# Hinge sums added to the copied attention scores by VectorE, and a new deal of TensorE's jobs

### Which function is being tuned?

```python
def _cope(q, sim, pos_emb):
    G = jax.nn.sigmoid(sim)
    P = jnp.flip(jnp.cumsum(jnp.flip(G, axis=-1), axis=-1), axis=-1)
    P = jnp.minimum(P, T_MAX - 1)                       # T_MAX = 64
    P_floor = jnp.floor(P)
    ...
    w = P - P_floor
    return w * E_ceil + (1.0 - w) * E_floor             # E = q @ pos_emb
...
sim = jnp.einsum('bid,bjd->bij', q, k) * scale
sim = sim + _cope(q, sim, pos_emb)
attn = jax.nn.softmax(sim, axis=-1)
out = jnp.einsum('bij,bjd->bid', attn, v)
```

### Which lines change?

The identity products go, and with them PE's wait for the hinge sums. In their place DVE adds `f` to the first 160 columns of `sx`, two instructions for each tile of queries, before it takes the maxima. ScalarE's wait before it writes a new `f` goes by these additions. The jobs of the slots are dealt out anew: `q` 1 and `kt` from slot 1 to slot 0; the `Y` jobs and the first four `gate` jobs in turns, two by two; two of the six `P` jobs from slot 5 to slot 4, and `V` 1 from slot 3 to slot 5, between the other `P` jobs.

```diff
             if t == 0:
-                jobs += [("bc", i - 1, 1, "act"), ("q", i + 2, 0, "act")]
+                jobs += [("bc", i - 1, 1, "act"), ("q", i + 2, 0, "act"), ("q", i + 2, 1, "act"), ("kt", i + 2, 0, "act")]
             elif t == 1:
-                jobs += [("q", i + 2, 1, "act"), ("kt", i + 2, 0, "act")]
-                jobs += [("Y", i + 1, x, "act") for x in range(6)] + [("gate", i + 2, x, "act") for x in range(4)]
+                for x in (0, 2, 4):
+                    jobs += [("Y", i + 1, x, "act"), ("Y", i + 1, x + 1, "act")]
+                    jobs += [("gate", i + 2, x, "act"), ("gate", i + 2, x + 1, "act")] if x < 4 else []
             elif t == 2:
                 jobs += [("key", i + 2, h, "act") for h in range(2)]
             elif t == 3:
-                jobs += [("V", i + 2, h, "act") for h in range(2)] + [("out", i - 1, x, "act") for x in (2, 3)]
+                jobs += [("V", i + 2, 0, "act")] + [("out", i - 1, x, "act") for x in (2, 3)]
             elif t == 4:
-                jobs += [("bc", i, 0, "act")] + [("gate", i + 2, x, "act") for x in (4, 5)]
+                jobs += [("bc", i, 0, "act")] + [("gate", i + 2, x, "act") for x in (4, 5)] + [("P", i + 2, x, "act") for x in (0, 1)]
             elif t == 5:
-                jobs += [("P", i + 2, x, "act") for x in range(6)]
+                jobs += [("P", i + 2, x, "act") for x in (2, 3)] + [("V", i + 2, 1, "act")] + [("P", i + 2, x, "act") for x in (4, 5)]
...
                     pe.wait_ge(s_ra, number("k", pair, 1))
-                    pe.wait_ge(s_f, pair + 1)
-                qp, kp, fp = q[pair % 3], k[pair % 2], f[pair % 2]
+                qp, kp = q[pair % 3], k[pair % 2]
...
-                                                kp[at, h * HB:(h + 1) * HB], start=True, stop=(h == 1))
-                for e in range(2):
-                    nc.tensor.matmul(score[e][:, 0:TAIL], ident[:, :], fp[:, :, e * T + t, :],
-                                     start=False, stop=True).then_inc(s_S, 1)
+                                                kp[at, h * HB:(h + 1) * HB], start=True, stop=True)
+                        if h == 1:
+                            last.then_inc(s_S, 1)
...
-                        act.wait_ge(s_S, 2 * T * (pair - 1))
+                        act.wait_ge(s_fsum, 2 * T * (pair - 1))
...
             def maxima(n):
 
                 pair, t = divmod(n, T)
+                if t == 0:
+                    dve.wait_ge(s_f, pair + 1)
                 for e in range(2):
                     dve.wait_ge(s_cp, 2 * n + e + 1)
+                    tail = sx[e][:, 0:TAIL].rearrange("p (a r) -> p a r", r=PER)
+                    nc.vector.tensor_tensor(tail, tail, f[pair % 2][:, :, e * T + t, :], ALU.add).then_inc(s_fsum, 1)
+                for e in range(2):
+                    dve.wait_ge(s_fsum, 2 * n + e + 1)
                     nc.vector.reduce_max(nmx[:, pair % 2, t, e:e + 1], sx[e][:, :], AX, negate=True).then_inc(s_max, 1)
```

More of the change, by code:

```diff
@@ L597, in cope_stage @@
         s_kl, s_cls = sem("late_keys_ready"), sem("classes_known")
+        s_fsum = sem("tail_scores_added")
         s_aux, s_xfree = sem("class_rows_ready"), sem("first_entries_used")
```

### What does the profiler show before the change?

The page is one execution under the profiler, slowest core; times in us unless marked ns, Lnnn a source line. Parts: engine busy times, 40 slices in busy tenths (PEclk is TensorE's granted clock), DMA queues, the critical chain, the costliest instruction groups (busy, mean ns, idle before and its releaser), DMA issues. The chain is left out here.

```text
span 5074.0 us, 62109 instructions
## 1 busy us (share of the span) xinstructions
PE 4298.2 (85%) x24778; PEld 2786.4 (55%) x24778; DVE 3063.5 (60%) x2962; ACT 2798.0 (55%) x4832; POOL 162.6 (3%) x180
## 2 busy tenths in 40 slices
PE   8997588998999899889899989988998987259992
PEld 3443355666666666556666656665566665236662
DVE  3667386777777766677777777666777774300002
ACT  3554257666666666666666666666666666101110
POOL 2000000000000000000000000000000000220004
PEclk9999789999999888989999998899899988579996
DMA  1000200000000000000000000000000000022113
GB/s 53 1 9 17 59 5 5 8 5 5 13 6 5 5 5 5 5 9 12 5 5 5 6 5 5 13 5 5 8 5 5 5 3 2 33 91 89 69 41 108
DMA packets 86718, 94.73 MB, mean 19 GB/s; under 512 B 20081, under 2 KB 75121, under 8 KB 86449
## 3 DMA queue, kind: packets, MB, share of 16 engines
q1 hardware_dynamic: 76592, 61.59, 3.9%
q0 software_dynamic: 9856, 29.37, 1.7%
HBM read 61.57 MB, written 29.36 MB: 18 GB/s over the span
## 5 line engine op out<-in xcount | busy, mean ns | idle before, releaser
L1166 DVE TENSOR_REDUCE nmx<-sx 128x1 f32<-128x1024 f32 x512 | 604.5, 1212 | 606.5 <-ACT sx L930 606.2
L1140 DVE SCALAR_TENSOR_TENSOR tmp<-p,tab 128x2560 f32<-128x2560 f32 (+6 forms) x448 | 804.3, 1795 | 107.7 <-ACT tab L1029 103.0
L1145 DVE TENSOR_TENSOR f<-f,tmp 128x2560 f32<-128x2560 f32 (+6 forms) x448 | 806.8, 1801 | 15.4
L728 PE MATMUL bank<-ident,ex 128*128 128x128 f32 x4096 | 557.3, 282 | 129.4 <-ACT exT L922 121.7
L922 ACT ACTIVATE exT<-bank 128x512 f32<-128x512 f32 x1024 | 543.5, 608 | 216.4 <-PE bank L728 216.3
L937 ACT ACTIVATE ex<-sx,nmx 128x1024 f32<-128x1024 f32 x512 | 582.3, 1143 | 10.3 <-DVE nmx L1166 9.5
L728 PEld LDWEIGHTS bank<-ident,ex 128*128 128x128 f32 x4096 | 455.4, 143 | 235.7 <-issue 197.9
L714 PE MATMUL score<-k,q 64*128 64x512 f32 x2048 | 575.1, 662 | 4.3 <-issue 4.3
L930 ACT ACTIVATE sx<-score 128x1024 f32<-128x1024 f32 x512 | 507.7, 1018 | 41.4 <-PE score L717 40.4
L742 PE MATMUL pv<-exT,values 128*64 128x256 f32 x4096 | 473.3, 384 | 2.3 <-DVE prod L1177 2.3
L820 PE MATMUL bank<-upto,early 128*128 128x165 f32 x1024 | 349.0, 491 | 102.3 <-ACT p L1009 51.7
(11 more groups left out here) (186 smaller groups left out, 5356.0 us busy)
## 6 DMA issues: line engine op xcount, KB each, us to landing
w<-in_L_ffn_w SPq DMA_DIRECT2D x16, 1024.0 KB, 11.0
x<-sorted_rows SPq DMA_DIRECT2D x8, 1024.0 KB, 6.3
sorted_results<-y POOLq DMA_DIRECT2D x8, 1024.0 KB, 11.2
turned_rows<-hT SPq DMA_DIRECT2D x4, 1024.0 KB, 4.3
saved_rows<-rows SPq DMA_DIRECT2D x1, 4096.0 KB, 14.1
hT<-turned_rows SPq DMA_DIRECT2D x4, 1024.0 KB, 5.3
wqk<-in_L_attn_Wq SPq DMA_DIRECT2D x32, 128.0 KB, 2.2
wqk<-in_L_attn_Wkv SPq DMA_DIRECT2D x32, 128.0 KB, 2.5
```

The lines of the kernel that those rows point to most:

```text
L728: last = nc.tensor.transpose(w[:, i * P:(i + 1) * P], ex[e][:, kt * P:(kt + 1) * P], ident[:, :])
L1140: chain.link(nc.vector.scalar_tensor_tensor(line.rearrange("p (c r) -> p c r", r=PER), p2s[pair % 2][:, a0:a1, :, :].rearrange("p a t r -> ...
L1145: last = nc.vector.tensor_tensor(part, part, line, ALU.add)
L1166: nc.vector.reduce_max(nmx[:, pair % 2, t, e:e + 1], sx[e][:, :], AX, negate=True).then_inc(s_max, 1)
```

### What were the times without the change?

| | |
|---|---|
| median of 3 runs | 5078.18 us (5076.06 to 5095.15) |
| the profiled execution, its time and its span | 5075.64 us, 5074.0 us |
| PE busy | 4298.2 us (85%) |
| DVE busy | 3063.5 us (60%) |
| ACT busy | 2798.0 us (55%) |
| granted TensorE clock, mean | 0.887 of full speed |
| first and last start of the identity products (L717) | 670.1 and 4270.0 us |

### What happened to the run time?

Run time went down by 4.2%.

The kernel takes 4872.83 us after the change (4871.31 to 4875.13, 4 runs) against 5086.66 us before in the same session: ratio 0.958, 95% interval 0.9554 to 0.9606, faster by 214 us.

What follows compares the result with a forecast made beforehand. PE was taken to bound the attention. From 5078 us, 117 us for the identity products and 50 us for the new order came off, giving about 4912 us, 8 in 10 between 4770 and 5040.

Steps and rivals of the forecast that it cites:

- PE bounds the attention, and DVE's additions stay hidden: Attention: PE works nearly without pause; 512 DVE additions, 0.3 us each, 150 us in all, should stay hidden.
- The identity products are won whole in the four even slots, 117 us, and not at all in the odd ones: Transposes: about 3.7 us a pair won in even slots, 117 us in 32 pairs; odd slots, set by ACT, count nothing.
- The new order wins 50 us through shorter bank waits: Y and P jobs: bank waits shrink perhaps 3 us a pair, about 1.2 us is added; some 50 us won.
- The prediction's path to a slower kernel: Slots 1 and 3 drop to half clock, DVE delays exponentials: 6 us a pair lost against 5 won, 5115 us; slower 0.08.
- The clock's gain and loss cancel: Gate sums: a third run earlier at full clock, V 1 enters the slow stretch; counted zero, up to 8 us a pair possible.

### Why the kernel got faster, and where the prediction was off

The main cause of the 214 us is TensorE's clock: in the kernel before, it fell to 1.2 GHz in slot 5 of nearly every pair of heads, and a pair had about 23.7 us at half clock; after the change this is about 10 to 14 us. The run that shows it added work: the kernel before with three useless products put into TensorE's 1.26 us wait ahead of the gate sums took 4799.6 us, 276 us less than before, with slot 5 at full clock (17.05 us against 23.4). The size follows from the same run. Its pairs with no time at half clock take 106.05 us, the pairs before 116.05 us, so 23.7 us at half clock cost 10 us, 0.42 us each. The change took some 11 to 12 us of them away, about 5 of the 6.8 us that a pair won. The other 2 us are the work that left TensorE: with the useless products in both kernels, pairs with no time at half clock take 106.05 and 103.97 us, and the kernels 4799.6 and 4751.3 us, so that the change itself is worth some 50 to 70 us.

The steps of the prediction, one by one:

- **PE bounds the attention, and DVE's additions stay hidden.** Right. An addition takes 317 ns (0.3 us estimated), DVE still waits 102.2 us in 1000 for copies, and ACT's wait for the maxima grew by only 9 us in the whole execution.
- **The identity products are won whole in the four even slots, 117 us, and not at all in the odd ones.** Half right. With the additions in place of the products and the jobs in their old order, slots 1 and 3 stayed at 16.5 and 10.47 us, and slots 0 and 2 won 0.75 us each; slot 6 with the clock up takes 15.49 us without the products and 16.25 us with them, 0.76 us. Slot 4 won nothing (11.22 us both times). The prediction had ACT done with its exponentials and copies by then in all four; in slot 4 it does two copies of 1024 columns into the gate inputs, 2.1 us, between its exponentials and the copies of the scores, so that the transposes come to wait for it (0.67 us). That makes 2.27 us a pair, some 73 us, for the 117 us forecast.
- **The new order wins 50 us through shorter bank waits.** Wrong: with the clock up it wins nothing. In pairs whose clock never fell, the old order takes 106.05 us (with the useless products) and the new order, identity products kept, 106.25 us. The waits that the prediction named did go, 1.63 us a pair between the `Y` jobs and 1.63 us between the gate sums. But what the new order adds, put at 1.2 us, comes to about 3.5 us by difference. Part of it are new waits of 1.26 us ahead of the `Y` jobs in slot 1 and 0.69 us ahead of the gate sums in slot 4. Behind that wait in slot 1 the clock now falls in some pairs (0.90 of full speed in one of them). The prediction's path to a slower kernel had such a fall, but from the missing identity products. The runs put it on the new order: with the additions and the old order slot 1 kept the clock in every pair but the first, with the new order and the products kept it lost it in some.
- **The clock's gain and loss cancel.** This is the step that failed most. The term was put at zero, with "up to 8 us a pair" named as what might come on top; it measured about 5 us a pair, some 150 us, and is the largest term. The products and the order together, forecast at 166 us, measured only some 50 to 70 us. The total came within the range because two terms too large stood beside one left out, and that was luck. (The price of the slower path, 6 us a pair lost against 5 won, adds up to 5110 us and not to the 5115 given; nothing hangs on it.)

Either part of the change alone does much of it: the additions alone gave 199 us and the new order alone 157 us. Both shorten the same half-clock time, so the gains do not add. Nor is it the second values job (`V` 1), now between the gate sums, that does it: with that job back in its old slot the kernel took 4860.3 us, no more than with it.

The Trainium skill's page "TensorE: Matmul & The Clock Gate" describes the same kind of thing for another kernel in its section "A second HAM failure mode: psum-queue depth-cycling" (HAM is its name for the unit that sets this clock): TensorE pauses briefly again and again as it cycles through PSUM banks, and its clock goes down and up between the bursts. The traces here agree: the waits are waits for banks, 0.60 and 1.26 us long in the kernel before, the same four products go from 0.80 to 1.47 us behind them, and filling the longer wait ended the fall in slot 5.

What stays open: why the clock falls in one pair and not in the next. With the additions alone two pairs have the same two waits in slot 5 (0.83 and 1.26 us in one, 0.82 and 1.26 us in the other), and it falls only in the second. So the unfilled wait is needed for the fall in slot 5 but not enough for it. The useless products both shorten the wait and add work, and no run tells the two apart. Why the additions, which leave this wait as it was, spare half of the pairs was not isolated.

### What carries over to other kernels?

Look at the granted clock by stage before pricing work taken off TensorE: here a wait of 1.26 us in each pair cost 10 us behind it, over four times what the removed products were worth. A bank wait that lets the clock fall can be filled, if need be with products that nobody reads, as long as they fit into the wait and write a bank that is already free. And where two parts of a change both keep the clock up, test each alone, and compare them once with the clock held: only that shows what the work itself is worth. Look, too, at jobs that take two banks right behind a row of transposes: the falls in slots 1 and 5 stood behind the wait for the second bank.

### What did the runs show of the hardware that was not expected?

Dead work made a TensorE-bound kernel faster by 5.5% (ratio 0.9454). The clock, once down, stayed down with the engine almost wholly busy: in the kernel before, a stretch of 6 us with 5.72 us of products and 4.47 us of weight loads was at 0.50. The mean period of a pair was the same to 0.2 us (109.1 to 109.3 us) in three kernels with different work: the changed one, the one with the additions alone and the one with slots 0 and 1 as before. It is closer still over whole repeats of the pattern that each falls into, five pairs, four pairs and one pair long: 109.2 us in each. So what one saved in a slot came back as time at half clock elsewhere, and runs that change one thing in such a loop don't add up. What holds the period there is not shown.
